# A conditional four-layer sequence kernel on Trainium2: order of the small work in the first layer, and place of the residual in the run loop

### What does this kernel compute?

```python
# layer 0: adapter with a matrix per domain, residual, layer norm
hidden = gelu(x @ down_W.T + down_b)                     # 128 -> 32
hidden = where(valid, hidden @ expert_W[domain].T + expert_b[domain], hidden)
hidden = hidden + domain_emb[domain]
x = layernorm((hidden @ up_W.T + up_b) + x) * ln_gamma + ln_beta
# layer 1: a feed-forward net per expert (8 of them), 128 -> 512 -> 128
h = gelu(x @ Wi[expert] + bi[expert])
x = layernorm(h @ Wo[expert] + bo[expert] + x) * gamma[expert] + beta[expert]
# layer 2: one of three nets by condition (two of two layers, one of three)
x = layernorm(x + where(c == 0, nr(x), where(c == 1, tsr(x), sr(x)))) * gamma + beta
# layer 3: rotate the features (0,1) of each four by theta, (2,3) by phi
out = stack([x0*cos(t) + x1*sin(t), -x0*sin(t) + x1*cos(t),
             x2*cos(p) + x3*sin(p), -x2*sin(p) + x3*cos(p)])
```

### What was edited?

In the first layer, the rank and its one-hot matrix (`rank`, `perm`) go behind the first bias add on VectorE, and the transpose of the bias (`bsumT`) goes ahead of the keys. The angles' reduction goes from VectorE to GpSimd, as seven operations in place of five, through a new tile `whole`. The four operations that fill `up_diag` go from GpSimd to ScalarE, ahead of the Sin table load. On ScalarE the squares of group 2 go ahead of the copies of the sines and of the vectors, and the load of the Gelu table goes behind the last `x1T`. On TensorE the product that sorts the sines goes behind line 536, and dummy products change in number: 7 for 6, and 1, 0, 5 for 2, 0, 4. On VectorE `of_tile`, `of_slot` and `to_rows` go to the front, and `spread_o` behind the first residual. GpSimd's `hold_r` goes ahead of the first root.

In the run loop, `residual(w + 1)` stands in iteration w between `scatter(w-3)` and `normalize(w-1)`, where `residual(w)` stood at the head of iteration w.

```diff
@@ -52,3 +52,3 @@
 NE = R_E + E0
-L0_WAITS = (2, 0, 4)
+L0_WAITS = (1, 0, 5)
 L0_SUMS = 2
@@ -125,2 +125,3 @@
 
+        whole = sb("whole", [B, 4])
         dom_i = sb("dom_i", [NE, B], i32)
@@ -519,3 +520,3 @@
             T.transpose(bank[6][:, 2 * P:2 * P + R_NR], vec_rows[:, :], ident[0:R_NR, 0:R_NR])
-            pe.wait_ge(up_diag_ready, 1)
+            pe.wait_ge(up_diag_ready, NG)
             pe.wait_ge(hid2_ready, 1)
@@ -526,5 +527,2 @@
             pe.wait_ge(perm_ready, 1)
-            pe.wait_ge(sines_ready, 1)
-            T.matmul(bank[6][0:B, 3 * P:3 * P + 8], perm[:, :], sines[:, :], start=True, stop=True
-                     ).then_inc(small_psum, 1)
             pe.wait_ge(win_ready, 1)
@@ -537,2 +535,5 @@
                          start=False, stop=True, skip_group_check=True).then_inc(o0_psum, 1)
+            pe.wait_ge(sines_ready, 1)
+            T.matmul(bank[6][0:B, 3 * P:3 * P + 8], perm[:, :], sines[:, :], start=True, stop=True
+                     ).then_inc(small_psum, 1)
             pe.wait_ge(slot_ready, 1)
@@ -540,3 +541,3 @@
                      start=True, stop=True).then_inc(cols_psum, 1)
-            keep_warm(6, 2)
+            keep_warm(7, 2)
             pe.wait_ge(cols_ready, 1)
@@ -689,2 +690,7 @@
 
+            act.wait_ge(up_mean_ready, 1)
+            act.wait_ge(up_zeros_ready, 1)
+            for g in range(NG):
+                V.activation(up_diag[g * A:(g + 1) * A, g, :], upT[g * A:(g + 1) * A, :], ACT.Identity,
+                             bias=up_mean[g * A:(g + 1) * A, 0:1]).then_inc(up_diag_ready, 1)
             V.activation(warm[:, 2:3], warm[:, 3:4], ACT.Sin)
@@ -695,3 +701,2 @@
             V.activation(sines[:, 5:8:2], ang[:, 2:4], ACT.Sin, scale=-1.0).then_inc(sines_ready, 1)
-            V.activation(warm[:, 1:2], warm[:, 3:4], ACT.Gelu)
 
@@ -710,2 +715,3 @@
             squares_0(0)
+            squares_0(2)
             act.wait_ge(small_psum, 2)
@@ -713,3 +719,2 @@
             V.copy(vecT[:, 0:R_NR], bank[6][:, 2 * P:2 * P + R_NR]).then_inc(small_ready, 1)
-            squares_0(2)
             scale_0(0, 1)
@@ -722,2 +727,3 @@
             last.then_inc(x1_ready, 1)
+            V.activation(warm[:, 1:2], warm[:, 3:4], ACT.Gelu)
             act.wait_ge(win_ready, 1)
@@ -835,2 +841,7 @@
 
+            dve.wait_ge(ident_ready, 1)
+            V.tensor_reduce(of_tile[:, :], ident[0:B, 0:B].rearrange("b (t r) -> b t r", r=BT), AX.X, ALU.add)
+            then(V.tensor_reduce(of_slot[:, :], ident[0:B, 0:B].rearrange("b (t r) -> b r t", r=BT), AX.X, ALU.add))
+            V.tensor_copy(to_rows[:, :, :], of_slot[:, :, None].to_broadcast([B, BT, S])).then_inc(spread_consts, 1)
+
             dve.wait_ge(ld_exp, 16)
@@ -865,10 +876,5 @@
 
-            dve.wait_ge(ld_bat, 32)
-            then(V.tensor_scalar(ang[:, 0:2], ang[:, 2:4], -1.0, HALF_PI, ALU.mult, ALU.add))
-            then(V.tensor_scalar(turns[:, :], ang[:, :], 1 / (4 * HALF_PI), ROUND, ALU.mult, ALU.add))
-            then(V.tensor_scalar(turns[:, :], turns[:, :], ROUND, None, ALU.subtract))
-            then(V.scalar_tensor_tensor(ang[:, :], turns[:, :], -TWO_PI_HIGH, ang[:, :], ALU.mult, ALU.add))
-            V.scalar_tensor_tensor(ang[:, :], turns[:, :], -TWO_PI_LOW, ang[:, :], ALU.mult, ALU.add
-                                   ).then_inc(angles_ready, 1)
-
+            dve.wait_ge(bias_psum, 1)
+            dve.wait_ge(xT_ready[1], 1)
+            V.transpose(bsumT[:, :], bank[1][:, 0:A]).then_inc(bsum_ready, 1)
             then(V.scalar_tensor_tensor(keys[:, :], exp_f[:, :], float(B), iota_r[:, :], ALU.mult, ALU.add))
@@ -877,8 +883,2 @@
             then(V.tensor_scalar(less[:, :], keys[:, :], keycol[:, 0:1], None, ALU.is_lt))
-            then(V.tensor_reduce(rank[:, :], less[:, :], AX.X, ALU.add))
-            V.tensor_scalar(perm[:, :], iota_r[:, :], rank[:, 0:1], None, ALU.is_equal).then_inc(perm_ready, 1)
-
-            dve.wait_ge(bias_psum, 1)
-            dve.wait_ge(xT_ready[1], 1)
-            V.transpose(bsumT[:, :], bank[1][:, 0:A]).then_inc(bsum_ready, 1)
 
@@ -894,2 +894,5 @@
             add_bias(0)
+            then(V.tensor_reduce(rank[:, :], less[:, :], AX.X, ALU.add))
+            V.tensor_scalar(perm[:, :], iota_r[:, :], rank[:, 0:1], None, ALU.is_equal).then_inc(perm_ready, 1)
+
             then(V.tensor_tensor(c_w[:, :, :], cw[:, None, :].to_broadcast([1, NW, E1]),
@@ -913,3 +916,2 @@
                             slot_of[:, None, :].to_broadcast([B, NW, BT]), ALU.is_equal).then_inc(slot_ready, 1)
-
             dve.wait_ge(o0_psum, 2)
@@ -932,11 +934,2 @@
             blocks = window_blocks(ENG.DVE, 0)
-            dve.wait_ge(ident_ready, 1)
-            V.tensor_reduce(of_tile[:, :], ident[0:B, 0:B].rearrange("b (t r) -> b t r", r=BT), AX.X, ALU.add)
-            then(V.tensor_reduce(of_slot[:, :], ident[0:B, 0:B].rearrange("b (t r) -> b r t", r=BT), AX.X, ALU.add))
-            V.tensor_copy(to_rows[:, :, :], of_slot[:, :, None].to_broadcast([B, BT, S])).then_inc(spread_consts, 1)
-            dve.wait_ge(tile_consts, 1)
-            dve.wait_ge(order_c_ready, 1)
-            V.scalar_tensor_tensor(spread_o[:, :], tile_less_rank[:, :], order_c[:, 0:1], of_tile[:, :], ALU.add, ALU.mult
-                                   ).then_inc(spread_o_ready, 1)
-
             dve.wait_ge(rstd_ready, 2)
@@ -997,4 +990,9 @@
             last.then_inc(xs0_ready, 1)
+            residual(0, blocks[0][0])
+            dve.wait_ge(tile_consts, 1)
+            dve.wait_ge(order_c_ready, 1)
+            V.scalar_tensor_tensor(spread_o[:, :], tile_less_rank[:, :], order_c[:, 0:1], of_tile[:, :], ALU.add, ALU.mult
+                                   ).then_inc(spread_o_ready, 1)
+
             for w in range(NW):
-                residual(w, blocks[w][0])
                 if w >= 1:
@@ -1009,2 +1007,4 @@
                                     ).then_inc(token_ready, 1)
+                if w + 1 < NW:
+                    residual(w + 1, blocks[w + 1][0])
                 if w >= 1:
@@ -1149,10 +1149,13 @@
             add_up_bias(1)
-            pool.wait_ge(up_mean_ready, 1)
-            pool.wait_ge(up_zeros_ready, 1)
-            pool.wait_ge(xb_ready, 2)
-            for g in range(NG):
-                then(V.tensor_scalar(up_diag[g * A:(g + 1) * A, g, :], upT[g * A:(g + 1) * A, :],
-                                     up_mean[g * A:(g + 1) * A, 0:1], 1.0, ALU.add, ALU.mult))
-            V.memset(mhalf[:, :], -0.5).then_inc(up_diag_ready, 1)
-
+            pool.wait_ge(ld_bat, 32)
+            then(V.tensor_scalar(ang[:, 0:2], ang[:, 2:4], -1.0, HALF_PI, ALU.mult, ALU.add))
+            then(V.tensor_scalar(turns[:, :], ang[:, :], 1 / (4 * HALF_PI), ROUND, ALU.mult, ALU.add))
+            then(V.tensor_scalar(turns[:, :], turns[:, :], ROUND, None, ALU.subtract))
+            for n, part in enumerate((TWO_PI_HIGH, TWO_PI_LOW)):
+                then(V.tensor_scalar(whole[:, :], turns[:, :], -part, None, ALU.mult))
+                last = V.tensor_tensor(ang[:, :], ang[:, :], whole[:, :], ALU.add)
+                if n == 0:
+                    then(last)
+            last.then_inc(angles_ready, 1)
+            V.memset(mhalf[:, :], -0.5)
             pool.wait_ge(ld_cond, 16)
@@ -1168,2 +1171,6 @@
 
+            pool.wait_ge(perm_ready, 1)
+            for c in range(3):
+                last = V.tensor_scalar(hold_r[:, c, :], perm[:, :], hold_b[:, c:c + 1], 1.0, ALU.mult, ALU.mult)
+            last.then_inc(hold_r_ready, 1)
             pool.wait_ge(sumsq_ready, 1)
@@ -1189,6 +1196,2 @@
             gather(1)
-            pool.wait_ge(perm_ready, 1)
-            for c in range(3):
-                last = V.tensor_scalar(hold_r[:, c, :], perm[:, :], hold_b[:, c:c + 1], 1.0, ALU.mult, ALU.mult)
-            last.then_inc(hold_r_ready, 1)
             pool.wait_ge(sines_r_ready, 1)
```

### Where does the old version spend its time?

The page is one execution under the profiler, slowest core; times in us unless marked ns, Lnnn a source line. Parts: engine busy times, 40 slices in busy tenths (PEclk is TensorE's granted clock), DMA queues, the critical chain, the costliest instruction groups (busy, mean ns, idle before and its releaser), DMA issues.

```text
span 77.9 us, 2086 instructions
## 1 busy us (share of the span) xinstructions
PE 67.8 (87%) x480; PEld 57.8 (74%) x480; DVE 49.8 (64%) x182; ACT 44.7 (57%) x150; POOL 45.1 (58%) x143
## 2 busy tenths in 40 slices
PE   4999997999689999999999999999999999994000
PEld 4975595878579999999999998976245999993000
DVE  3968988662931254666666775666698067897920
ACT  0343599748429465767677664333737498887500
POOL 5991657065059267777777784444492056779770
PEclk9999999999999999999999999999999999999955
DMA  0590599976831454463233340000000000012132
GB/s 1 148 204 15 161 313 287 292 173 203 268 102 55 147 207 129 105 189 120 96 124 140 123 147 4 4 0 0 0 0 0 8 0 0 0 34 59 32 78 67
DMA packets 7924, 7.86 MB, mean 101 GB/s; under 512 B 1991, under 2 KB 5033, under 8 KB 7913
## 3 DMA queue, kind: packets, MB, share of 16 engines
q1 hardware_dynamic: 7156, 7.38, 32.5%
q10 hardware_dynamic: 660, 0.16, 1.1%
q0 software_dynamic: 96, 0.20, 0.8%
HBM read 7.21 MB, written 0.52 MB: 99 GB/s over the span
## 4 chain that ended last, share of the span: by engine, by line
PE 40%; DVE 25%; POOL 13%; issue 10%; ACT 4%; DVEq 3%; POOLq 3%
PE bank L560 10%; PE bank L573 9%; PE bank L610 3%; POOL rstd L1204 3%; DVE xrT L962 3%; POOLq L327 2%; POOL vpe L1203 2%; DVE w_diag L860 2%; DVE st L967 2%; DVE y_b L1052 2%; DVE mv L968 2%; DVE z L1041 2%; PE bank L615 2%; PE bank L570 2%; PE bank L616 2%
## 5 line engine op out<-in xcount | busy, mean ns | idle before, releaser
L730 ACT ACTIVATE hT<-bank,vecT 128x128 f32<-128x128 f32 x56 | 16.0, 368 | 11.5 <-PE bank L560 11.4
L560 PE MATMUL bank<-xs,wi_st 128*128 128x128 f32 x112 | 14.9, 278 | 0.4 <-POOL xs L1185 0.4
L573 PE MATMUL bank<-wo,hT 128*128 x112 | 15.0, 277 | 0.0
L560 PEld LDWEIGHTS bank<-xs,wi_st 128*128 128x128 f32 x112 | 13.5, 192 | 0.7 <-issue 0.6
L573 PEld LDWEIGHTS bank<-wo,hT 128*128 128x128 f32 x112 | 13.7, 192 | 0.0
L975 DVE TENSOR_SCALAR z<-bank,mv,rstd 128x128 f32<-128x128 f32 x14 | 5.7, 410 | 8.9 <-POOL rstd L1204 6.0
L1185 POOL COPY xs<-x1T 128x32 f32 x54 | 8.9, 208 | 3.4 <-ACT x1T L721 3.0
L763 ACT ACTIVATE h<-bank,vecT 128x512 f32<-128x512 f32 (+1 forms) x13 | 7.5, 589 | 5.0 <-PE bank L610 3.3
L1203 POOL TENSOR_SCALAR vpe<-mv 128x1 f32<-128x1 f32 x14 | 3.1, 221 | 10.6 <-DVE mv L968 10.5
L1204 POOL TENSOR_TENSOR rstd<-vpe,mhalf 128x1 f32<-128x1 f32 x14 | 7.9, 566 | 1.2
L452 PE MATMUL bank<-busy 128*128 128x128 f32 x42 | 7.4, 337 | 1.1 <-DVE busy L822 1.1
(11 more groups left out here) (192 smaller groups left out, 138.5 us busy)
## 6 DMA issues: line engine op xcount, KB each, us to landing
wi_st<-in_L_cond_Wi SPq DMA_DIRECT2D x14, 256.0 KB, 2.8
x_tok<-in_x SPq DMA_DIRECT2D x2, 256.0 KB, 4.2
out_x<-y SPq DMA_DIRECT2D x15, 16.0 KB, 1.4
w<-in_L_cond_w_sr SPq DMA_DIRECT2D x1, 128.0 KB, 3.6
w2s<-in_L_cond_w_sr SPq DMA_DIRECT2D x1, 128.0 KB, 3.0
out_x<-y ACTq DMA_DIRECT2D x5, 16.0 KB, 1.6
ew<-in_L_cond_expert_W ACTq DMA_DIRECT2D x1, 64.0 KB, 3.3
up_rows<-in_L_cond_up_W SPq DMA_DIRECT2D x1, 64.0 KB, 3.8
```

What stands on the lines that cost most here:

```text
L560: last = T.matmul(up_chunk(w, c), wi_st[:, w % 3, c * P:(c + 1) * P], xs[:, w % NXS, :], start=True, stop=True)
L573: last = T.matmul(o, hT[:, w % 2, c * P:(c + 1) * P], wo[:, bass.ds(e, 1), c, :], start=False, stop=(c == NC1 - 1))
L730: last = V.activation(hT[:, w % 2, c * P:(c + 1) * P], up_chunk(w, c), ACT.Gelu, bias=vecT[:, bass.ds(e * NC1 + (R_BI + c), 1)])
```

### How long did it take before?

| | before |
|---|---|
| median of 3 runs | 79.76 us (79.55 to 79.78) |
| profiled execution, its own time | 79.84 us |
| profiled execution, span from first to last instruction | 77.9 us |
| PE busy | 67.8 us (87% of the span), 480 instructions |
| DVE busy | 49.8 us (64%), 182 instructions |
| ACT busy | 44.7 us (57%), 150 instructions |
| POOL busy | 45.1 us (58%), 143 instructions |

### What happened to the run time?

Faster: a run takes 4.1% less time than it did.

| | before | after |
|---|---|---|
| median | 79.66 us (79.43 to 79.78) | 76.55 us (76.00, 76.25, 76.85 and 80.94) |
| ratio of the times, 95% interval | | 0.959 (0.9515 to 0.9665) |
| profiled execution, its own time | 79.84 us | 76.25 us |
| span | 77.9 us | 74.5 us |

The execution of 80.94 us ran in a slower state, at a mean granted clock of 0.936 against 0.968 to 0.989, and the ratio leaves it out. What lies outside the span went from 1.93 to 1.77 us. The forecast was 76.9, with 76.3 to 78.0 as its range. Two more sets of runs of the same kernel are among the experiments: 76.89 and 76.78.

What follows compares the result with a forecast made beforehand. No single engine was taken as the bound: VectorE held up the first layer, VectorE with GpSimd the later windows. Gains 1.32 + 1.29 + 0.36 = 2.97 us, from 79.84 to 76.87, called 76.9; range 76.3 to 78.0.

Steps and rivals of the forecast that it cites:

- up_diag on ScalarE: First layer: four operations ahead of the Sin load take 1.3 us, 1.66 without overlap; squares of group 0 gain 0.50.
- Ranks and angles, 0.63 on line 522: First layer: hid2 starts 0.70 us earlier, line 522 0.63 earlier; the angles on GpSimd take at most 3.1 us, at no cost.
- that rival: Sin table lacks Square, Copy or Identity: one more 1.28 us load ahead of the squares, time 77.4 us; chance 0.05.
- Line 536, 0.72: First layer, TensorE: line 536 starts at 15.18 us in place of 15.90, 0.72 gained, two small passes giving 0.09.
- z of group 1, 1.32: First layer, VectorE: z follows the register loads at once and starts 1.32 us earlier, as does line 560.
- The tables' cover: VectorE: the three table operations, 0.46 us, fit into its 0.50 wait before exp_f; without that, 0.1 into the window arithmetic.
- Gelu's load behind x1T: ScalarE: the first Gelu could start 0.5 us behind line 560, perhaps 0.3 late; no cost, or 0.3 without cover.
- hold_r: GpSimd, first layer: three operations from 12.6 to 13.9 us, ahead of the sums of squares at 14.9; holds nothing unless perm is over 1 us late.
- The loop, 1.29: Run loop: VectorE's loop falls to 1.96 us, below TensorE's 2.005 per window; eleven windows take 22.06 for 23.35, 1.29 gained.
- The text's own sign of being wrong: Run loop: the forecast would be wrong if the time from st to z grew by over 0.05 us.
- Behind the loop, 0.36: From the loop to the last back transpose: TensorE's own work is 4.66 of 5.02 us, so 0.36 gained.
- the head gives less: Rival, first layer: up_diag or sines run longer, or register loads grow; 0.60 stays gained, 0.72 not: 77.6 us; chance 0.14.

Runs made afterwards that it cites:

- the split: Version with VectorE's two register loads moved, plus one of the four up_diag operations on GpSimd ahead of the angles, against the kernel before: 75.91 us, ratio 0.9529.
- neither half's trace: Two runs with part of the change each, against the kernel before: first layer changed only, 78.24 us; residual moved in the run loop only, 77.96 us.

### Why the prediction held, point by point

The path was the one that was forecast: the head's small work, then the loop's pace, then the last back transpose. One term was wrong, up_diag on ScalarE (item 2), and the head gave 0.17 less than forecast. That the first measurement still lies 0.35 below 76.9, and the profiled one 0.62 below 76.87, is luck: the early clock, the tail and what lies outside the span gave 0.79 together.

1. *Ranks and angles, 0.63 on line 522*: 0.54. The mechanism held in part: hid2 starts 0.63 earlier from 513 (2.32 to 1.69; 0.70 had been worked out), and TensorE's own order is next late. Mis-sized is "line 519 at 12.37 and some 0.1": from the start of that transpose to the next product is 0.20. The text names the ranks as what holds the add and has the angles only as a cost on GpSimd; the runs give the ranks' place 0.13, and 0.41 was there without it. Their full weight can't show, because the add next waits for TensorE's line 502. The seven angle operations took 8.90 to 11.19 on GpSimd, 2.3 us, inside the bound of 3.1.
2. *up_diag on ScalarE, "I take 1.3"*: this term was wrong. It is 1.67, the dear bound from the nearest row of the same form; the four operations with a bias column, 0.40 each, follow each other every 0.42, so the overlap of 0.1 that the sum took from the cheap side is not there. So the squares gained 0.13 (3.89 to 3.76 from 513) and not 0.50. It cost nothing, as the split shows. The table load took its 1.28 with nothing behind it, and the sines' table served Square, Copy and Identity: three loads in all, and that rival falls.
3. *Line 536, 0.72*: 0.58. The 0.09 from line 522 is carried on, and the two small passes gave 0.04 where I took 0.09. The dummies cost nothing.
4. *z of group 1, 1.32*: 1.17, the same 0.14 carried on. The loads then had 1.2 us with z right behind; from z to the loop 2.60 against 2.58. "GpSimd's second root next, with 0.3 to spare" was exact, and moving the loads paid those 0.30. The tables' cover held, if barely: exp_f at 4.78 in both kernels.
5. *Gelu's load behind x1T*: it ended at 21.39, and the first Gelu started 0.84 behind line 561. That is not late: it is 0.84 in before too, and with the load back behind the sines. The 0.5 of the text was too short, and the 0.3 for which it wanted cover did not arise. Line 561 to the eleven windows is 5.74 in both.
6. *hold_r*: 12.35 to 13.25, ahead of the sums of squares at 14.79. Nothing.
7. *The loop, 1.29*: 1.30, but one of its sources was not the one I named. With the new head the pace of VectorE's loop was worth 0.90; 0.40 was the pause, which is in neither half's trace. Taking the loop's excess as the difference of its length to TensorE's pace gave the right sum because all excess goes, whatever caused it; it would have been wrong for a change that only made VectorE's loop a little shorter. The nearly nil margin in every other window is there (xrT at 33.87, z at 34.20 with no idle time between) and costs TensorE nothing. The text's own sign of being wrong, st to z longer by over 0.05, was just passed in the second and third windows (1.60 and 1.58 before, 1.65 and 1.64 after; the third root took 0.63 in place of 0.56). Behind the third it grew by 0.04 at most, and the windows stayed at 2.00 to 2.01.
8. *Behind the loop, 0.36*: 0.35.

Sum of the terms: 2.97 predicted; 1.15 + 1.30 + 0.35 = 2.80 measured, and 0.63 from the early clock and the tail, with 0.16 outside the span. The rival "the head gives less" was right in its sign, by 0.17 in place of its 0.7.

### What carries over to other kernels?

Measure a stage from a mark inside it rather than from the start of the program, or a shift of everything is booked as a gain of the stage. When a loop is slower than its slowest engine, look for single long windows before dividing the excess by their number: one pause and a steady pace need different cures. And an instruction that ends just ahead of a waiting product is not yet its cause: make it earlier and see whether the product moves.

### What did the runs show of the hardware that was not expected?

- The moment at which TensorE's full clock is granted differs between executions of one program. It is recorded at 3.91 us (tables back) at the earliest and at 7.11 (the first set with the loads moved) at the latest in the fourteen traces here, with TensorE on dummy products from 1.1 in all of them. The first wide product takes from 1.10 to 1.97 us, and the first transposes of x start between 5.37 and 6.42. In a kernel bound by TensorE from there on, up to 1 us of the time hangs on it.
- In four of the fourteen traces VectorE has, in the first layer or the loop, a pause of about 0.4 us that nothing releases: in before at 47.1 to 47.6, with four tables back at 17.95 to 18.42, with three at 17.86 to 18.32, with two more operations ahead of the register load at 42.91. In the changed kernel there is none that TensorE felt. Its cause is open, and each place was seen in one execution of its program.
- VectorE's instructions behind a register load of its sequencer wait for its end: 0.78 and 0.35 us for the two ahead of z here, and z starts 0.05 behind the second.
